# Graph kernel: another order of work in the prologue, in each iteration and at the end of the first step

## The diff under test

- VectorE, slot 3: the next iteration's first one-hot (`build_src_onehot`) goes ahead of the split, and the split ahead of the join.
- TensorE, every slot: fetch, sum, pre-activation, in place of fetch, pre-activation, sum.
- Prologue: msgT is zeroed by VectorE and no longer by ScalarE; a one-column Sqrt is ScalarE's first activation; turning and folding w2 goes behind the projections, and its ScalarE copies behind them too; GpSimd makes node_ids ahead of its share of the normalization and fills the bias row of lhs behind it; the degrees are set between the fourth and the fifth part copy; TensorE waits for fetch_ids only where it first uses them, and for the folded weights only after iteration 0.
- Tail of the first step: the P half of the two tiles is computed, added and stored on its own (bank 6), then the Q half (bank 7).

The diff, cut to its core:

```diff
             pool.wait_ge(ids_ready, 1)
-            nc.gpsimd.memset(lhs[WINDOW + CE:K_PRE, :, :], 1.0).then_inc(bias_ready, 1)
-            pool.wait_ge(bias_ready, 1)
+            nc.gpsimd.iota(node_ids[:, :, :], pattern=[[P, NODE_TILES], [0, P]], base=ID_BASE, channel_multiplier=1,
+                           allow_small_or_imprecise_dtypes=True).then_inc(ids_ready, 1)
             for b, (t0, n) in enumerate(BATCHES):
...
                     last.then_inc(pool_norm_done, 1)
-            nc.gpsimd.iota(node_ids[:, :, :], pattern=[[P, NODE_TILES], [0, P]], base=ID_BASE, channel_multiplier=1,
-                           allow_small_or_imprecise_dtypes=True).then_inc(ids_ready, 1)
+            pool.wait_ge(pool_norm_done, sum(dve_share(n) < n for _, n in BATCHES))
+            nc.gpsimd.memset(lhs[WINDOW + CE:K_PRE, :, :], 1.0).then_inc(bias_ready, 1)
+            pool.wait_ge(bias_ready, 1)
...
-            def clear_messages(m):
-                nc.scalar.activation(m, iota_part[:, :].to_broadcast([P, NP]), ACT.Copy, scale=0.0).then_inc(msg_zero, 1)
             def root(b, t0, n):
...
             act.dma_start(w1sd[:, :, :], we1[0:2 * C, :].rearrange("(k p) c -> p k c", k=2)).then_inc(w1_in, 16)
-            act.dma_start(w2[:, :], we2).then_inc(w2_in, 16)
-            act.dma_start(be2_col[:, :], be2.rearrange("o c -> c o")).then_inc(w2_in, 16)
             act.wait_ge(consts_ready, 1)
-            clear_messages(msgT[:, :])
+            nc.scalar.activation(root_warm[:, :], eps[:, :], ACT.Sqrt)
             root(0, *BATCHES[0])
...
                     stage_table(b - 1, *BATCHES[b - 1], 0, p_prod, p_staged)
-                if b == TURN_AT:
-                    act.wait_ge(w2_turned, 1)
-                    nc.scalar.activation(w2T[:, :], bank[6][:, 0:C], ACT.Copy).then_inc(w2T_ready, 1)
-                if b == FOLD_AT:
-                    act.wait_ge(folded, 1)
-                    nc.scalar.activation(w21[:, :], bank[6][:, 2 * C:4 * C], ACT.Copy).then_inc(fold_ready, 1)
-                    nc.scalar.activation(be21[:, :], bank[6][0:1, 0:2 * C], ACT.Copy).then_inc(fold_ready, 1)
             stage_table(len(BATCHES) - 1, *BATCHES[-1], 0, p_prod, p_staged)
...
             nc.scalar.activation(window_ids_ps, window_ids[:, :], ACT.Copy).then_inc(ids_placed, 1)
-            act.wait_ge(weights_in, 16 * W_DMAS)
-            nc.scalar.activation(tail_rows[0:1, :], tail_rows[0:1, :], ACT.Copy, scale=2.0).then_inc(fold_ready, 1)
+            def copy_turned():
+                act.wait_ge(w2_turned, 1)
+                nc.scalar.activation(w2T[:, :], bank[6][:, 0:C], ACT.Copy).then_inc(w2T_ready, 1)
+                act.wait_ge(weights_in, 16 * W_DMAS)
+                nc.scalar.activation(tail_rows[0:1, :], tail_rows[0:1, :], ACT.Copy, scale=2.0).then_inc(fold_ready, 1)
+            def copy_folded():
+                act.wait_ge(folded, 1)
+                nc.scalar.activation(w21[:, :], bank[6][:, 2 * C:4 * C], ACT.Copy).then_inc(fold_ready, 1)
+                nc.scalar.activation(be21[:, :], bank[6][0:1, 0:2 * C], ACT.Copy).then_inc(fold_ready, 1)
...
-                act.wait_ge(tile_staged, s * TURNS + t + 1)
                 rows = bass.ds(t * P, n * P)
+                if n > 1 and s < STEPS - 1:
+                    act.wait_ge(tail_p_staged, s + 1)
+                else:
+                    act.wait_ge(tile_staged, s * TURNS + t + 1)
                 tile = tile_out if n == 1 else tail_out
...
                                   ).then_inc(p_stored[s + 1], 16)
-                    act.dma_start(q_tab[s + 1][rows, :].rearrange("(t p) c -> p t c", t=n), tile[:, 0:n, 1, :]
-                                  ).then_inc(q_stored[s + 1], 16)
                     if split:
...
                                              ).then_inc(first_parts, 1)
+                    if n > 1:
+                        act.wait_ge(tile_staged, s * TURNS + t + 1)
+                    act.dma_start(q_tab[s + 1][rows, :].rearrange("(t p) c -> p t c", t=n), tile[:, 0:n, 1, :]
+                                  ).then_inc(q_stored[s + 1], 16)
                 else:
...
                 act.wait_ge(p_staged, len(BATCHES))
-                for t0, n in BATCHES:
+                copy_turned()
+                for t0, n in BATCHES[:4]:
                     part_first(t0, n)
                 set_degrees()
+                for t0, n in BATCHES[4:]:
+                    part_first(t0, n)
+                copy_folded()
                 act.wait_ge(ident_ready, 1)
...
             with act.Else():
+                copy_turned()
                 set_degrees()
+                copy_folded()
                 for s in range(STEPS):
...
-                pe.wait_ge(w2_in, 32)
                 nc.tensor.transpose(bank[6][:, 0:C], w2[:, :], ident[:, :]).then_inc(w2_turned, 1)
...
                     pe.wait_ge(w1_in, 16)
-                if b == TURN_AT:
-                    turn_w2()
-                if b == FOLD_AT:
-                    fold_w2()
                 if b >= 1:
...
                     pe.wait_ge(tile_copied, 2 * (s * LOOP_TILES + t + 1))
+                if n > 1 and s < STEPS - 1:
+                    for k, into, done in ((0, bank[6], tail_p_prod), (1, bank[7], tile_prod)):
+                        for j in range(n):
+                            nodes = slice((t + j) * P, (t + j + 1) * P)
+                            o = into[:, j * C:(j + 1) * C]
+                            nc.tensor.matmul(o, msgT[:, nodes], w21[:, k * C:(k + 1) * C], start=True, stop=False)
+                            last = nc.tensor.matmul(o, deg_one[0:1, nodes], be21[:, k * C:(k + 1) * C], start=False, stop=True)
+                        last.then_inc(done, 1)
+                    return
                 for j in range(n):
...
                         pe.wait_ge(src_onehot_ready, U * (s * ITERS + i) + U)
+                        if first and s == 0:
+                            pe.wait_ge(fetch_ids_ready, 1)
                         spread_ids(i + 1)
...
                         fetch_rows(s, i, u)
-                    pre_activation(s, i, u, first and s == 0)
                     if u >= 2 or not first:
...
                         sum_messages(s, seq, (u - 2) % U, first and s == 0 and u - 2 < MB)
+                    pre_activation(s, i, u, first and s == 0)
...
             pe.wait_ge(ids_placed, 1)
-            pe.wait_ge(fold_ready, 3)
             pe.wait_ge(weights_in, 16 * W_DMAS)
+            turn_w2()
             with pe.If(flag == 0):
...
                 pe.sem_inc(rows_fetched, U)
-                pe.wait_ge(fetch_ids_ready, 1)
+                fold_w2()
                 for s in range(STEPS):
                     if s > 0:
+                        pe.wait_ge(tile_staged, s * TURNS)
                         pe.wait_ge(parts_ready, len(BATCHES) + s * TURNS)
...
                         pe.wait_ge(parts_ready, len(BATCHES))
+                        pe.wait_ge(fold_ready, 3)
                     with pe.Fori(1, LAG) as i:
...
                     pe.wait_ge(msgs_added, (s + 1) * GROUPS)
+                    pe.wait_ge(rows_joined, FETCHES * (s + 1) * ITERS)
                     update_tiles(s, LOOP_TILES, False, TAIL_TILES)
             with pe.Else():
+                fold_w2()
+                pe.wait_ge(fold_ready, 3)
                 for s in range(STEPS):
...
+            nc.vector.memset(msgT[:, :], 0.0).then_inc(msg_zero, 1)
             tile_stats(0, *BATCHES[0])
...
                 tile = tile_out if n == 1 else tail_out
+                if s < STEPS - 1 and n > 1:
+                    for k, made, source, done in ((0, (tail_p_prod, s + 1), bank[6], tail_p_staged),
+                                                  (1, (tile_prod, s * TURNS + t + 1), bank[7], tile_staged)):
+                        dve.wait_ge(*made)
+                        nc.vector.tensor_tensor(tile[:, 0:n, k, :], source[:, 0:n * C].rearrange("p (t c) -> p t c", t=n),
+                                                base_tab[:, bass.ds(t, n), k, :], ALU.add).then_inc(done, 1)
+                    return
                 if s < STEPS - 1:
...
                         add_gathered(s, seq, it, (u - 1) % U, opening)
+                    if u == U - 1 and not (last and s == STEPS - 1):
+                        build_src_onehot(s, i + 1, 0)
+                    if u == U - 1 and tile and not first_tile and s < STEPS - 1:
+                        split_tiles(s, i - LAG - 1)
                     if u in PE_GROUPS and not opening:
                         join_rows(s, i, PE_GROUPS.index(u))
-                    if u == U - 1 and tile and not first_tile and s < STEPS - 1:
-                        split_tiles(s, i - LAG - 1)
-                    if u == U - 1 and not (last and s == STEPS - 1):
-                        build_src_onehot(s, i + 1, 0)
                     if u >= 3 or not first:
```

More of the change, by code:

```diff
@@ L40 @@
 TURNS = LOOP_TILES + 1
-TURN_AT = 2
-FOLD_AT = 4
```

(8 more changed lines are left out.)

## What the kernel has to compute

```python
h = maximum(layernorm(x), 0)                      # x: 3125 nodes x 128
for _ in range(2):                                # MESSAGE_STEPS
    e = concatenate([h[src], h[dst], edge_attr])  # 53125 edges, sorted by dst
    m_ij = relu(e @ We1 + be1) @ We2 + be2        # We1: 288 x 128, We2: 128 x 128
    h = h + segment_sum(m_ij, dst, num_segments=3125)
return x + h + bias
```

## Baseline

| | before |
|---|---|
| time, median of 3 runs | 1009.57 us (1009.1 to 1009.64) |
| time of the profiled execution | 1009.95 us, span 1008.0 us |
| mean granted TensorE clock | 0.967 of full speed |
| PE (TensorE matmul) busy | 916.1 us, 91% |
| DVE (VectorE) busy | 568.5 us, 56% |
| ACT (ScalarE) busy | 437.7 us, 43% |
| POOL (GpSimd) busy | 705.8 us, 70% |
| chain of waits that ended last | PE 45%, DMA 28%, DVE 8%, issue 7%, POOL 7% |

### Profiler output for the unedited kernel

One profiled execution on the slowest core, in us unless ns is written; L12 is line 12 of the kernel. 1 busy time (PEld: TensorE's weight loads), 2 busy tenths in 40 slices (PEclk: granted clock), 3 DMA queues, 4 the chain that ended last, 5 costly groups with the idle time before them and its releaser, 6 DMA issues.

```text
span 1008.0 us, 25699 instructions
## 1 busy us (share of the span) xinstructions
PE 916.1 (91%) x6730; PEld 708.4 (70%) x6730; DVE 568.5 (56%) x1279; ACT 437.7 (43%) x786; POOL 705.8 (70%) x755
## 2 busy tenths in 40 slices
PE   4399999999999999999997999999999999999997
PEld 4377767767767767767774677777777777777775
DVE  6366556556556556556553554656565555556553
ACT  5544434435435435435432344444444454444432
POOL 6677776776776776776733777777777777777773
PEclk9779999999999999999997998999999999999998
DMA  5534444434434434434422444444444444444431
GB/s 161 149 96 109 114 105 106 109 101 105 109 101 104 108 102 105 107 102 103 108 73 55 110 107 105 111 110 113 107 110 109 111 109 106 112 110 112 109 106 49
DMA packets 118485, 106.76 MB, mean 106 GB/s; under 512 B 53655, under 2 KB 86813, under 8 KB 118461
## 3 DMA queue, kind: packets, MB, share of 16 engines
q1 hardware_dynamic: 82204, 52.68, 20.0%
q0 software_dynamic: 23360, 47.89, 19.6%
q10 hardware_dynamic: 12896, 5.90, 2.0%
HBM read 98.18 MB, written 8.19 MB: 106 GB/s over the span
## 4 chain that ended last, share of the span: by engine, by line
PE 45%; DMA 28%; DVE 8%; issue 7%; POOL 7%; ACT 2%; DVEq 1%; SPq 0%; POOLq 0%; ACTq 0%
PE bank L598 23%; DMA gath<-p_tab,src_idx 20%; PE bank L588 8%; PE bank L618 7%; DMA src_idx<-src_groups 7%; POOL gath L338 6%; DVE src_onehot L817 2%; PE bank L624 2%; PE bank L641 2%; PE bank L642 2%; DVE gath L824 1%; DVE act_in L847 1%; DVE rest L798 1%; PE bank L534 1%; DVE p_parts L800 1%
## 5 line engine op out<-in xcount | busy, mean ns | idle before, releaser
L338 POOL DMA_INDIRECT gath<-p_tab,src_idx x730 | 689.6, 945 | 282.1 <-issue 192.9
L598 PE MATMUL bank<-p_parts,src_onehot 128*128 128x384 bf16 x1275 | 230.1, 332 | 35.5 <-DVE src_onehot L817 31.9
L447 ACT ACTIVATE act_in<-act_in 128x512 f32<-128x512 f32 x208 | 129.9, 625 | 284.1 <-DVE act_in L847 276.9
L588 PEld LDWEIGHTS bank<-rhs,lhs 97*128 97x128 f32 x1664 | 217.4, 195 | 30.8 <-ACT fetch_ids L499 11.0
L588 PE MATMUL bank<-rhs,lhs 97*128 97x128 f32 x1664 | 224.0, 278 | 16.4 <-ACT fetch_ids L499 10.8
L847 DVE TENSOR_TENSOR act_in<-bank,gath 128x512 f32<-128x512 f32 x208 | 142.4, 685 | 157.6 <-DMA gath<-p_tab,src_idx 113.3
L598 PE MATMUL bank<-p_parts,hT 128*128 128x384 bf16 x1275 | 229.5, 331 | 0.5 <-DVE gath L824 0.4
L618 PE MATMUL bank<-onehot,act_in 128*128 128x64 f32 x1664 | 210.7, 270 | 5.2 <-issue 4.0
L618 PEld LDWEIGHTS bank<-onehot,act_in 128*128 128x128 f32 x1664 | 204.3, 193 | 5.6 <-issue 5.6
L598 PEld LDWEIGHTS bank<-p_parts,src_onehot 128*128 128x128 bf16 x1275 | 120.7, 100 | 116.8 <-issue 41.6
L440 ACT ACTIVATE lhs<-dst_rows,window_neg 64x512 f32<-64x512 int32 x208 | 147.2, 708 | 68.4 <-DVE tile_out L890 64.3
(11 more groups left out here) (87 smaller groups left out, 305.9 us busy)
## 6 DMA issues: line engine op xcount, KB each, us to landing
dst_rows<-dst_row SPq DMA_DIRECT2D x208, 128.0 KB
lhs<-edge_t SPq DMA_DIRECT2D x208, 64.0 KB
gath<-p_tab,src_idx POOLq DMA_INDIRECT x730
rhs<-q_tab SPq DMA_DIRECT2D x208, 32.0 KB
src_idx<-src_groups SPq DMA_DIRECT2D x208, 2.0 KB
p_tab<-base_tab SPq DMA_DIRECT2D x6, 256.0 KB, 2.2
q_tab<-base_tab SPq DMA_DIRECT2D x6, 256.0 KB, 2.2
p_tab<-tile_out ACTq DMA_DIRECT2D x23, 64.0 KB
```

Source lines behind the costliest of these rows:

```text
L338: nc.gpsimd.indirect_dma_start(gath[:, u, j, :], None, p_tab[s], bass.IndirectOffsetOnAxis(ap=src_idx[:, u, j:j + 1], axis=0)).then_inc(ga ...
L447: nc.scalar.activation(act_in[:, u, :, :], act_in[:, u, :, :], ACT.Relu).then_inc(relu_done, 1)
L588: last = nc.tensor.matmul(bank[PRE_BANK[u]][:, j * C:(j + 1) * C], lhs[:, u, j * P:(j + 1) * P], rhs[:, u, :], start=True, stop=True)
L598: last = nc.tensor.matmul(fetched, src_onehots[u // SPREAD][:, t, :], p_parts[s][:, t, :, :].rearrange("p k c -> p (k c)"), start=(t == 0) ...
```

## A guess before measuring

The prediction took TensorE to bound the first step and GpSimd's gathers the second. One-hot order, prologue and tail summed to 1009.6 - 23.5 - 5.3 - 2.6 = 978 us, range 970 to 988.

## Timing with the edit

The kernel now needs 2.7% less time.

The changed kernel takes 981.85 us (median of 4 runs, 981.47 to 984.25); the kernel before, over its 4 runs, 1009.40 us (1009.1 to 1009.64). The ratio is 0.9732, 95% interval 0.9715 to 0.9749: 27 us faster. The profiled span fell from 1008.0 to 980.2 us.

A forecast was written before the change was run, and what follows sets the result against it.

The forecast's parts named there:

- The main cause: First step, iterations 4 to 24: building the one-hot first removes TensorE's 1.12 us wait, 21 x 1.12 = 23.5 us.
- the rest of the iteration stays as it was: First step: TensorE's new slot order changes little in itself; an iteration without the wait is 17.73 us, TensorE still the limit.
- the wait in iteration 0 moves with the degrees: Prologue: VectorE waits for the degrees until 43.03; they come about 5.3 us earlier, and iteration 0 with them.
- The moved weight copies: Prologue: weight copies moved off ScalarE's path, with VectorE clearing msgT, bring the degrees about 5.3 us earlier together.
- The tail: End of first step: P alone is half of TensorE's 4.76 us and the add's 0.69 us, about 2.6 us earlier.
- The second step: Bound by GpSimd's gathers, half an iteration (7 gathers) taking 8.74 us; only its start moves.
- The feared case: Second step: sums waiting for gathered rows lose 1.25 us per iteration, 32 us, ending at 1011 us; chance of slower 0.04.

## Review

### Why the prediction was right, and where it missed

The prediction said 978 us, and 981.85 us were measured. The change won 27.5 us, of which 25 come from the new order of VectorE's work in one slot; the forecast was 31.4 us.

**The main cause: right, and slightly larger than said.** It was forecast that the wait of TensorE for the next iteration's one-hot, 1.12 us in each of 21 iterations, would go once VectorE builds that one-hot ahead of split and join: 23.5 us. With that order of VectorE's work alone put into the kernel before it took 985.81 us, 0.9751 of the time before, 25 us less, and an iteration among 4 to 24 took 17.68 in place of 18.87 us, 1.19 us less each. That is 0.07 us more than the wait as the profile gives it. The one-hot needs only the ids that TensorE spreads before the fetch of slot 3, while the join needs that fetch's end, so VectorE sat idle for 3.94 us with the one-hot queued behind the join. The Trainium skill ("PSUM — Partial Sum Buffer", section "Engine vs sequencer instructions") calls VectorE's queue strictly first in, first out. The trace agrees: the one-hot started at 263.00 though its input had been ready from about 258.9.

**That the rest of the iteration stays as it was: wrong, and the main miss.** The prediction took the new slot order of TensorE (fetch, sum, pre-activation) as one that "changes little in itself", and took the iteration without the wait at 17.73 us. It is 17.94 us with the new slot order and 17.68 us with the old one. Put back to fetch, pre-activation, sum, with all else as changed, the kernel took 0.9669 of the time before, against 0.9732: about 6 us less by these ratios, and 5.6 us less at the second step's first gather; the spans, with a second step that happened to be 2.1 us longer, differ by 3.5 us. The forecast had looked for waits only (in iterations 4 to 24 each sum's relu was indeed done in time) and not for what the order costs an engine that is never idle. A pre-activation takes 1.00 us start to start ahead of a fetch, and 0.89 us ahead of a sum. Three of the four slots pay this; in the fourth a tile update that is 0.10 us shorter makes up for it. The same order put alone into the kernel before made it slower by 0.5%. Why a pre-activation takes longer in that place stays open.

**That the wait in iteration 0 moves with the degrees: nearly.** VectorE was forecast to enter iteration 0 about 5.3 us earlier and did so 4.80 us earlier (38.23 for 43.03). The reasons were named in part. The first root, ScalarE's square root for the normalization, no longer stands behind the clearing of msgT (2.87 us), and no longer behind a table load of ScalarE either, which the forecast did not name: before, one of 1.28 us stood between clearing and root, and the one-column Sqrt now brings it on at 2.98, early enough that the root at 5.69 still waits 1.22 us for VectorE's statistics. The reciprocal behind the root came 3.49 us earlier. The moved weight copies, to which the forecast gave a share, show hardly any: ScalarE's first copy of the P table into bf16 parts came 3.56 us earlier (32.98 for 36.54), and the remaining 1.24 us are those three of the seven such copies that now stand behind the degrees. No run takes the parts of the prologue one by one. TensorE's first fetch came only 4.0 us earlier. In iteration 0 the new slot order puts the sum of group 0, which waits for its relu, ahead of the pre-activation of slot 2, and with the old slot order the first fetch came at 55.95 instead of 56.71. But it also came early, at 55.98, with the new slot order and the degree products (the small bf16 products that count the edges of each node) moved behind the pre-activation, so how much of these 0.76 us is that wait's stays open.

**The tail: right in kind and nearly in size.** Forecast 2.6 us, as half of 4.76 and of 0.69 us (exactly halved they give 2.7). The trace shows 2.44 for 4.70 us from TensorE's first matmul to the add, and 0.42 for 0.69 us in the add; with the old tail put back into the changed kernel the first gather came 2.1 us later. A part of this is the clock's: TensorE's first 0.8 us of the tail ran at a granted clock of 0.95, while before the whole tail ran at 0.50. At 0.50 from the start, as in the changed kernel with the old slot order, it is 3.00 in place of 2.44 us. So the split itself is worth 1.7 us on TensorE, less than the half of the 4.70 us that was forecast.

**The second step: right.** It was said to be bound by GpSimd's gathers and only to start earlier. It lasted 465.4 us after and 466.3 us before, and half an iteration took 8.73 and 8.74 us. Over all eight kernels measured it lasted 464.8 to 467.4 us with the new slot order and 464.7 to 467.5 us with the old one, so the 0.9 us are no gain of the change. The feared case, sums that wait for gathered rows and hold up the pre-activations behind them, did not come: TensorE was busy for 436.8 of the 465.2 us there and had time to spare.

**The sum.** Counted by the start of the second step's gathers, in the order in which the runs add the parts: VectorE's order -24.9 us, prologue and tail together -7.6 us (with the old slot order), new slot order +5.6 us, together -26.9 us. Of the 7.6 us, 4.9 are won by the first fetch of iteration 1, 0.4 in iterations 1 to 3 and 2.2 behind the fetch of iteration 25, where the tail is. Forecast for VectorE's order, prologue, tail and slot order were -23.5, -5.3, -2.6 and 0. The terms that were named hold to about 1.4 us; the one taken as nothing made most of the difference, and it was masked a little by the first, which came out larger than forecast.

### What to carry to other kernels

An instruction that is ready early but queued behind one that waits is worth looking for first: compare when its inputs were done with when it started, and move it into the idle time of its own engine. Once the wait of the limiting engine is gone, the order of its own work is a cost of its own: read it start to start, with different neighbours, before moving anything in it "for free". A wait does not absorb work placed just anywhere in the loop; it absorbs only what lies between the event on which it hangs and the wait itself.

### What the runs showed of the hardware that was not expected

On TensorE at a granted clock of 1.00, eight fp32 matmul instructions (four tiles of a pre-activation) took 0.89 us start to start ahead of an fp32 message sum and 0.99 to 1.04 us ahead of bf16 products; a message sum took 0.84 us ahead of an fp32 pre-activation and 0.94 us ahead of bf16 products. Ahead of the fp32 tile update a pre-activation took 1.00 us, and the update's first part 0.53 in place of 0.63 us. One order had 0.05 us per slot more than the number of changes of type gives. What causes these differences stays open.

ScalarE's table load took 1.28 us in both kernels. Before, the one ahead of the first root held up the prologue; placed ahead of VectorE's first statistics by a Sqrt of one column, it held up nothing, since the root then still waited 1.22 us for them.

At the end of the first step, behind a pause of TensorE of about 1.9 us, the last sum and its degree products ran at a granted clock of 1.00 in one kernel (1.3 us) and of 0.50 in a nearly equal one (2.0 us). A difference of 0.7 us between kernels at such a place can be the clock's and not the edit's.
